# Layer 2's graph attention in one stage with operands in two rounded parts, and layer 0's pseudo-inverse by its symmetry

## The chip, the core and the metric

The kernel runs on one core of one Trainium2 chip. The metric is the time of one execution on the device in microseconds. Three runs of the kernel before took 3585.89, 3587.22 and 3592.23 us, median 3587.22. Five engines work side by side, each through its own instructions in order: TensorE (PE; its weight loads are listed as PEld), VectorE (DVE), ScalarE (ACT), GpSimd (POOL) and SyncE (SP), whose queue starts most DMA transfers. They order themselves by semaphores.

## The reference

A graph of 512 nodes with 512 features goes through four layers, each `x += gnn(norm(x)) + mixer(norm(x))` and then `x += ffn(norm(x))`. Two places are touched here. In layer 0's mixer (8 heads, 256 landmarks) a 256 x 256 matrix per head is inverted by iteration:

```
z = x.T / (max(col) * max(row))          # x: softmax over landmarks
for _ in range(6):
    xz = x @ z
    z = 0.25 * z @ (13*I - xz @ (15*I - xz @ (7*I - xz)))
```

Layer 2's graph attention has four heads of width 512:

```
q, k, v = x @ Wq + bq, x @ Wk + bk, x @ Wv + bv      # (n, 4, 512)
alpha = (q[dst] * k[src]).sum(-1) / sqrt(512)        # per edge
attn = softmax over the edges into dst
x_attn = segment_sum(attn * v[src], dst) + x @ Wskip + bskip   # (n, 2048)
h = x_attn @ Wlin + blin + x_attn[:, :512]
return layernorm(h) * gamma + beta
```

The kernel holds the edges as a dense 512 x 512 matrix of counts (`edges_to`), adds a large negative mask where it is zero, and multiplies the exponentials by the counts.

## The kernel before

The program is a chain of stages. Each `Stage` is a block with a queue of instructions for every engine, and ends with all engines meeting; semaphores are handed out anew. 512 features lie as 4 chunks of 128 partitions, and PSUM has eight banks of 128 x 512 float32.

`pinv_stage` keeps eight heads, one to a bank. A step is a loop body of 48 TensorE groups (`PE_STEP`): the product XT·Z for the eight heads; a turn (four 128 x 128 transposes a head) of its copy XZ; twice the product XZT·Q; the product ZT·Q; and a turn of Z. VectorE makes Q as a constant matrix less the bank (constants 7, 15 and 13 on the diagonal) after the first, second and third product, and copies the turned Z into ZT; ScalarE copies XZ, XZT and Z out of the banks. Each engine goes head by head, so that TensorE has seven other heads between what it makes and what it needs.

`layer2_gnn` begins with `prepare` (norm of x into xn, its transpose xnT; SP issues the first weight loads there). Then for each of four heads there are three stages: `g2_qkv` (`products_stage`: q, k and v, 12 tiles over eight banks; ScalarE adds the bias of q and k, VectorE that of v), `g2_attention` (`softmax_stage`: scores, mask and maximum, exponential, weighing, transposes), and `g2_values` (attention times v and x times Wskip, 8 pairs to a tile, into the four chunks of the head in xT). Weight loads of a stage are issued at the start of the stage before. Last come `g2_lin` (xT times Wlin, 16 pairs to a tile), `g2_first` (16 transposes that bring the first 512 columns back and add them) and the norm. All products are float32, recorded as two matmuls each.

`split_product` (L161) is what the expert layers and others use: each operand is rounded to float32r (high) and the rest is kept in a second tile (low), and a product is three matmuls, high x high, high x low, low x high.

## Time and profile before

| | |
|---|---|
| median of three runs | 3587.22 us |
| profiled execution | 3585.39 us |
| its span, first to last instruction | 3583.7 us |
| mean granted TensorE clock | 0.888 |
| busy PE / DVE / ACT / POOL | 2978.4 / 1872.0 / 1174.6 / 653.7 us |
| pseudo-inverse | about 476 to 868 us, its loop 490 to 868 |
| layer 2's graph attention, first product to the norm's start | 1869.4 to 2315.0 us |

Times are from the span's start. A row of the timeline is a run of equal instructions: start, time to the end of the last, engine, line, operation, output and inputs, count, and in brackets the idle time before with what ended it. A float32 matmul appears as two. The time of one matmul there reaches to the end of its pipeline, so the pace is read from starts. The granted clock is a share of 2.4 GHz; 0.5 is 1.2 GHz.

### The profile page before, as it was taken

What the parts mean: (1) busy time and instruction counts of PE and PEld (TensorE: products, weight loads), DVE (VectorE), ACT (ScalarE), POOL (GpSimd) and SP (SyncE); (2) the same over time, 40 slices, a digit from 0 to 9 for tenths busy, and PEclk for the clock granted to TensorE, in tenths of its full rate; (3) what the DMA queues carried; (4) which work ended last, traced back from release to release, by engine and by line L of the source; (5) the groups of instructions that cost most, each with busy time, mean ns of one, the idle gap of its engine ahead of it and who ended that gap; (6) DMA issues with size and microseconds to landing.
All of it is one profiled execution on the core that took longest, in us unless ns stands there. A gap on an engine that the chain in (4) does not pass through costs nothing. (4 is left out here: it accounts for less than half of the span.)

```text
span 3583.7 us, 33610 instructions
## 1 busy us (share of the span) xinstructions
PE 2978.4 (83%) x11466; PEld 1961.2 (55%) x11466; DVE 1872.0 (52%) x3088; ACT 1174.6 (33%) x1991; POOL 653.7 (18%) x394
## 2 busy tenths in 40 slices
PE   8897889999769978799979999776979999985503
PEld 3432358887358844578854444345656777743201
DVE  7454453333568832579851111124656766735496
ACT  0132232222358820258841111011226666611200
POOL 3352000000045530136540000000012333200000
PEclk9998879998789988799989999976989999997756
DMA  3201000000169931469961111011232222220100
GB/s 128 79 5 38 0 1 0 0 0 0 59 260 387 387 124 50 158 228 381 385 249 42 40 47 59 6 56 41 100 109 75 80 82 83 71 85 0 38 0 12
DMA packets 104932, 353.75 MB, mean 99 GB/s; under 512 B 13536, under 2 KB 27744, under 8 KB 79584
## 3 DMA queue, kind: packets, MB, share of 16 engines
q1 hardware_dynamic: 86944, 305.92, 22.7%
q0 software_dynamic: 17856, 46.16, 4.5%
q8 instruction: 72, 1.18, 0.1%
q14 instruction: 60, 0.49, 0.0%
HBM read 327.79 MB, written 24.25 MB: 98 GB/s over the span
## 5 line engine op out<-in xcount | busy, mean ns | idle before, releaser
L157 PE MATMUL banks<-pool 128*128 128x256 f32 (+4 forms) x2936 | 869.5, 456 | 62.4 <-PEq L143 40.4
L157 PEld LDWEIGHTS banks<-pool 128*128 128x128 f32 (+2 forms) x2936 | 535.2, 195 | 360.6 <-issue 299.4
L1618 DVE TENSOR_TENSOR f_experts_low<-f_raw,f_experts_high 128x2048 fp32r<-128x2048 f32 x128 | 384.8, 3043 | 84.7 <-ACT f_experts_high L1562 84.7
L1562 ACT CAST f_experts_high<-f_raw 128x2048 fp32r<-128x2048 f32 x192 | 366.6, 1915 | 118.2 <-PE banks L168 87.2
L1474 POOL TENSOR_TENSOR f_experts_low<-f_raw,f_experts_high 128x2048 fp32r<-128x2048 f32 x64 | 329.8, 5155 | 277.3 <-ACT f_experts_high L1562 277.2
L266 POOL TENSOR_TENSOR x<-x,branches 128x512 f32<-128x512 f32 x16 | 19.7, 1259 | 1463.8 <-POOLq L143 983.4
L157 PE MATMUL banks<-xnT,pool 128*128 128x512 f32 x560 | 254.9, 613 | 30.2 <-DMA pool<-in_m_Wqkv 24.4
L166 PE MATMUL banks<-f_experts_high,f_experts_x_high 128*128 128x512 f32 x544 | 217.3, 399 | 8.5 <-DVE f_experts_low L1618 7.1
L168 PE MATMUL banks<-f_experts_high,f_experts_x_low 128*128 128x512 f32 x544 | 214.1, 394 | 0.0
L167 PE MATMUL banks<-f_experts_low,f_experts_x_high 128*128 128x512 f32 x544 | 213.3, 392 | 0.0
L2202 PEld LDWEIGHTS banks<-g3e_messages,g3e_weighted_one_hots 128*128 128x128 f32 x840 | 159.4, 190 | 81.9 <-issue 67.4
L2202 PE MATMUL banks<-g3e_messages,g3e_weighted_one_hots 128*128 128x256 f32 x840 | 204.1, 379 | 0.0
L157 PEld LDWEIGHTS banks<-xnT,pool 128*128 128x128 f32 x560 | 109.6, 197 | 171.7 <-issue 145.7
L155 PE MATMUL banks<-ident,pool 128*128 128x128 f32 x200 | 39.6, 361 | 181.3 <-PEq L143 180.3
L829 DVE SCALAR_TENSOR_TENSOR pool<-banks,scores 128x512 f32<-128x512 f32 x144 | 99.6, 692 | 165.2 <-PE banks L157 165.2
L2243 ACT ACTIVATE g3e_weighted_one_hots<-g3e_one_hots,g_edge_rows 128x128 f32<-128x128 f32 x560 | 175.0, 389 | 5.8 <-DVE g3e_one_hots L2268 5.7
L2147 POOL DMA_INDIRECT pool<-node_table,g_edge_rows x96 | 98.2, 1023 | 427.4 <-SPq L143 219.3
L498 POOL DMA_INDIRECT sorted_edge_rows<-branches,dst_i x128 | 125.7, 982 | 169.4 <-SPq L143 77.1
L2049 DVE TENSOR_TENSOR g_v<-banks,g_rows 128x512 f32<-128x512 f32 x16 | 11.1, 692 | 258.9 <-PE banks L157 258.9
L2200 PE MATMUL banks<-g3e_messages,g3e_weighted_one_hots 128*128 128x512 f32 x280 | 145.8, 602 | 0.0
L2282 DVE TENSOR_TENSOR g3e_hidden_parts<-exps,g3e_hidden_parts 64x512 fp32r<-64x512 f32 x105 | 72.4, 690 | 136.4 <-ACT g3e_hidden_parts L2238 136.4
L157 PE MATMUL banks<-pool,xnT 128*128 128x512 f32 x320 | 139.1, 592 | 0.0
(424 smaller groups left out, 4673.2 us busy)
## 6 DMA issues: line engine op xcount, KB each, us to landing
f_raw<-in_f_pieces SPq DMA_DIRECT2D x192, 1024.0 KB, 7.7
pool<-in_f_W SPq DMA_DIRECT2D x32, 512.0 KB, 4.3
pool<-in_m_Wqkv SPq DMA_DIRECT2D x9, 1024.0 KB, 7.8
slot_rows<-xnT SPq DMA_DIRECT2D x2, 3840.0 KB, 19.7
branches<-slot_rows SPq DMA_DIRECT2D x30, 256.0 KB, 8.1
expert_rows<-branches SPq DMA_DIRECT2D x30, 256.0 KB, 8.2
pool<-in_g_Wq SPq DMA_DIRECT2D x4, 1024.0 KB, 5.8
pool<-in_g_Wk SPq DMA_DIRECT2D x4, 1024.0 KB, 8.0
```

The lines of the kernel that those rows point to most:

```text
L157: last = nc.tensor.matmul(out, left, right, start=(j == 0), stop=(j == n - 1))
L166: nc.tensor.matmul(out, left, right, start=start and j == 0, stop=False)
L167: nc.tensor.matmul(out, left, right_low, start=False, stop=False)
L168: last = nc.tensor.matmul(out, left_low, right, start=False, stop=stop and j == n - 1)
L498: core.nc.gpsimd.indirect_dma_start(out=core.sorted_rows, out_offset=bass.IndirectOffsetOnAxis(ap=core.dst_i[:, t:t + 1].bitcast(U32), axi ...
L829: nc.vector.scalar_tensor_tensor(out=Q[:, h], in0=bank(h), scalar=-1.0, in1=matrix, op0=ALU.mult, op1=ALU.add).then_inc(vec, 1)
L1474: nc.gpsimd.tensor_tensor(flat(low[n % RING][:]), raw[n % RAW][:], flat(high[n % RING][:]).bitcast(F32), ALU.subtract).then_inc(split_pool, 1)
L1562: nc.scalar.copy(flat(high[n % RING][:]), raw[n % RAW][:]).then_inc(high_ready, 1)
L1618: nc.vector.tensor_tensor(flat(low[n % RING][:]), raw[n % RAW][:], flat(high[n % RING][:]).bitcast(F32), ALU.subtract).then_inc(split, 1)
L2200: nc.tensor.matmul(scalars, hot[:, lane, 0, :], whole[:, 0:BANK], start=j == 0, stop=j == GROUP - 1)
L2202: last = nc.tensor.matmul(vectors[:, 0:2 + m:1 + m, :], hot[:, lane, m + 1, :], by_m[:, m:4:3 - m, :], start=False, stop=False, skip_group ...
L2243: last = nc.scalar.activation(hot[:, k % LANES, m, :], mark[:, k % 4, :], ACT.Copy, scale=y[m][:, k, :])
```

## The change

In `pinv_stage` A = X·Z is taken as its own transpose. The turn of XZ goes, and the fifteen constant with it: with A·A formed once, Q = 7I - A is multiplied by A·A, and -15A + 13I is added by VectorE. `PE_STEP` is 40.

In `layer2_gnn` the stages between `prepare` and the norm become one, `heads_stage`. Its order is a list of items: q, k, s (scores), t (transposes), x (values with skip), v, l (the head's part of the last product), with t, x and l of a head behind the scores of the next. Every product but the transposes goes by `split_product`. Units of all items but l turn through banks 4 to 7; l adds up over the heads in banks 0 to 3. Weights come as 20 pieces of a megabyte into three raw buffers, are rounded by ScalarE and subtracted by VectorE into two pairs. GpSimd makes the low part of v, and adds the identity to four blocks of the first piece of Wlin, which replaces `g2_first`. The twelve-section pool isn't opened there; three tiles that are free in this layer serve as raw buffers, xnT after x is split.

```diff
@@ pinv_stage
-    PE_STEP, V_STEP, A_STEP = 48, 32, 24
+    PE_STEP, V_STEP, A_STEP = 40, 32, 24
-            for matrix, value in ((seven, 7.0), (fifteen, 15.0), (thirteen, 13.0)):
+            for matrix, value in ((seven, 7.0), (thirteen, 13.0)):
 # VectorE, a step
-                for j, matrix in enumerate((seven, fifteen, thirteen)):
-                    for h in range(HEADS):
-                        dve.wait_ge(made, s * PE_STEP + (0, 16, 24)[j] + h + 1)
-                        nc.vector.scalar_tensor_tensor(out=Q[:, h], in0=bank(h), scalar=-1.0, in1=matrix, ...)
+                for h in range(HEADS):
+                    dve.wait_ge(act_, s * A_STEP + 8 + h + 1)
+                    nc.vector.scalar_tensor_tensor(out=Q[:, h], in0=A[:, h], scalar=-1.0, in1=seven, ...)
+                for h in range(HEADS):
+                    dve.wait_ge(made, s * PE_STEP + 8 + h + 1)
+                    nc.vector.scalar_tensor_tensor(out=A[:, h], in0=A[:, h], scalar=-15.0, in1=thirteen, ...)
+                for h in range(HEADS):
+                    dve.wait_ge(made, s * PE_STEP + 16 + h + 1)
+                    dve.wait_ge(vec, s * V_STEP + 16 + h + 1)
+                    nc.vector.tensor_tensor(A[:, h], bank(h), A[:, h], ALU.add).then_inc(vec, 1)
 # TensorE, a step
                     multiply(h, XT, Z)
                 for h in range(HEADS):
                     pe.wait_ge(act_, s * A_STEP + 8 + h + 1)
-                    pe.wait_ge(vec, s * V_STEP + 8 + h + 1)
-                    turn(h, XZ)
+                    multiply(h, A, A)
                 for h in range(HEADS):
                     pe.wait_ge(act_, s * A_STEP + 16 + h + 1)
-                    multiply(h, XZT, Q)
-                for h in range(HEADS):
-                    pe.wait_ge(vec, s * V_STEP + 16 + h + 1)
-                    multiply(h, XZT, Q)
+                    pe.wait_ge(vec, s * V_STEP + 8 + h + 1)
+                    multiply(h, B, Q)
                 for h in range(HEADS):
                     pe.wait_ge(vec, s * V_STEP + 24 + h + 1)
-                    multiply(h, ZT, Q)
+                    multiply(h, ZT, A)
...
@@ new: HeadPlan and heads_stage
+        self.items = [("q", 0), ("k", 0), ("s", 0), ("v", 0)]
+        for n in range(1, G2_HEADS):
+            self.items += [("q", n), ("k", n), ("s", n), ("t", n - 1), ("x", n - 1), ("v", n), ("l", n - 1)]
+        self.items += [("t", G2_HEADS - 1), ("x", G2_HEADS - 1), ("l", G2_HEADS - 1)]
...
 # SyncE: pieces are the weights of q, k, v, x, l in that order
+            for p, (kind, n) in enumerate(plan.pieces):
+                if p < len(first_loads):
+                    continue
+                if p < G2_RAW:
+                    sp.wait_ge(x_split, 4)
+                else:
+                    sp.wait_ge(w_split, p - G2_RAW + 1)
+                landed[p] = core.load(sp, raw[p % G2_RAW], source)
 # TensorE
+            for kind, n in plan.items:
+                if kind in "qkvxl":
+                    pe.wait_ge(w_split, p + 1)
+                if kind == "q" and n == 0:
+                    pe.wait_ge(x_split, 4)
+                if kind == "s":
+                    pe.wait_ge(freed, plan.units["k", n, 3] + 1)
+                if kind == "l":
+                    pe.wait_ge(freed, plan.units["x", n, 3] + 1)
+                for i in range(4):
+                    if kind != "l":
+                        if u >= 4:
+                            pe.wait_ge(freed, u - 3)
...
+                    if kind == "t":
+                        pe.wait_ge(weighed, 4 * n + i + 1)
+                        ... four transposes of exps
+                    if kind == "x":
+                        split_product(nc, bank(u), [(parts(weight, c, block), parts(x, c, everything)) for c in range(4)], stop=False)
+                        if i == 0:
+                            pe.wait_ge(v_split, 4 * n + 4)
+                            pe.wait_ge(freed, plan.units["t", n, 3] + 1)
+                        last = split_product(nc, bank(u), [(parts(v, c, block), parts((a_high, a_low), c, everything)) for c in range(4)], start=False)
 # ScalarE; high_weights(p) waits for the last product with piece p - 2
+            for load in params:
+                load().wait(act)
+            high_weights(0)
+            for c in range(4):
+                round_x(c)
+            high_weights(1)
+            for kind, n in plan.items:
+                for i in range(4):
+                    if kind in "qktx":
+                        round_unit(kind, n, i)
+                    if kind == "s":
+                        expo(n, i)
+                    if kind == "v":
+                        round_v(n, i)
+                if kind in "qkvxl" and plan.piece((kind, n)) + 2 < len(plan.pieces):
+                    high_weights(plan.piece((kind, n)) + 2)
 # VectorE
+            low_weights(0)
+            for c in range(4):
+                split_x(c)
+            low_weights(1)
+            for kind, n in plan.items:
+                for i in range(4):
+                    if kind in "qktx":
+                        split_unit(kind, n, i)
+                    if kind == "s":
+                        shift(n, i)
+                    if kind == "v":
+                        add_v(n, i)
+                    if kind == "x" and n + 1 < G2_HEADS:
+                        weigh(n + 1, i)
+                    if kind == "q" and n == 1:
+                        weigh(0, i)
+                if kind in "qkvxl" and plan.piece((kind, n)) + 2 < len(plan.pieces):
+                    low_weights(plan.piece((kind, n)) + 2)
+            for i in range(4):
+                dve.wait_ge(summed, 4 * (G2_HEADS - 1) + i + 1)
+                nc.vector.tensor_tensor(core.branches[:, i, :], core.bank(i), rows[:, 4, :], ALU.add)
...
@@ layer2_gnn
+        raw = [core.edges_from[:], core.branches[:], core.xnT[:]]
         def issue(sp):
+            L[0] = core.load(sp, raw[0], weights(w["g2_Wq"], (0, DIM)))
             L["cols"] = core.load(sp, cols[:], w["g2_cols"])
-            load_head(0, before_attention)(sp)
+            L[1] = core.load(sp, raw[1], weights(w["g2_Wk"], (0, DIM)))
             L["rows"] = core.load(sp, rows[:], ...)
...
+        heads_stage(core, w, [L[0], L[1]], raw, rows, cols, mask, [lambda: L["cols"], lambda: L["rows"]])
+        norm_turn_stage(core, "g2_norm", core.branches, core.branches, scale=rows[:, 5, :], shift=rows[:, 6, :])
```

`round_unit` is ScalarE's rounding of a bank into the high tile, `split_unit` VectorE's bank less that (which frees the bank), `shift` scale, mask and maximum of a unit of scores, `weigh` counts, sum, reciprocal and division, `low_weights` the raw piece less its high part, and `add_v` the bias of v.

## Rows read from the trace of the kernel before

**Rows 1.** The page's head: the span and the engines' busy time.
```profile
span 3583.7 us, 33610 instructions
PE 2978.4 (83%) x11466; PEld 1961.2 (55%) x11466; DVE 1872.0 (52%) x3088; ACT 1174.6 (33%) x1991; POOL 653.7 (18%) x394
```
**Rows 2.** Windows: stretch, length, busy PE, PEld, DVE, ACT, POOL, clock, DMA, GB/s.
```profile
490.00:863.00 373.00, 372.56 (x1895) 331.79 (x1896) 126.43 (x193) 84.77 (x152) 0.00 (x0) 0.99 0.00 0
1869.40:2314.90 445.50, 410.69 (x976) 182.67 (x976) 71.42 (x136) 56.68 (x97) 0.00 (x0) 0.96 0.12 46
1600.00:1850.00 250.00, 241.00 (x1136) 198.42 (x1134) 204.91 (x120) 188.69 (x160) 153.69 (x32) 0.99 0.91 353
1866.50:1873.30 6.80, 5.83 (x13) 3.34 (x14) 1.76 (x4) 1.72 (x4) 0.00 (x0) 0.51 1.06 413
```
**Rows 3.** Timeline of the pseudo-inverse: constants, first copies, the end of a step.
```profile
488.14 0.48 DVE L815 MEMSET scores<- 128x512 f32 x1 [0.17 <-DVE scores L817]
489.19 0.16 DVE L819 TENSOR_TENSOR pinv_tops<-pinv_tops 128x1 f32<-128x1 f32 x1
...
498.45 0.59 ACT L843 COPY pool<-banks 128x512 f32<-128x512 f32 x1 [1.14 <-DVE pool L829]
...
551.10 3.66 PE L862 MATMUL banks<-ident,pool 128*128 128x128 f32 x32
...
554.59 5.78 PE L157 MATMUL banks<-pool 128*128 128x256 f32 x26
```
**Rows 4.** Timeline of the graph attention: first products, gaps, last product, the norm's start.
```profile
1869.44 29.52 PE L157 MATMUL banks<-xnT,pool 128*128 128x512 f32 x64 [0.92 <-PEq L143]
...
1967.76 27.70 PE L157 MATMUL banks<-xnT,pool 128*128 128x512 f32 x64 [1.03 <-PEq L143]
...
2220.75 0.66 PE L155 MATMUL banks<-ident,exps 128*128 128x128 f32 x4 [3.29 <-DVE exps L410]
...
2222.98 1.11 PE L155 MATMUL banks<-ident,exps 128*128 128x128 f32 x4 [1.57 <-DVE exps L410]
...
2255.29 55.17 PE L157 MATMUL banks<-pool 128*128 128x512 f32 x128 [1.03 <-PEq L143]
...
2314.98 0.69 DVE L291 BATCH_NORM_STATS2 stats<-g_v 128x6 f32<-128x512 f32 x1 [0.32 <-PEq L143]
```
**Rows 5.** Timeline of TensorE in layer 1's experts: starts of two groups, twelve apart.
```profile
1728.44 0.39 PE L166 MATMUL banks<-f_experts_high,f_experts_x_high 128*128 128x512 f32 x1
...
1731.16 0.39 PE L166 MATMUL banks<-f_experts_high,f_experts_x_high 128*128 128x512 f32 x1
```
**Rows 6.** Timeline of ScalarE in the first head: its wait for the rows.
```profile
1876.44 0.69 ACT L2046 ACTIVATE pool<-banks,g_cols 128x512 f32<-128x512 f32 x1 [7.29 <-DMA g_rows<-in_g_rows]
```
**Rows 7.** Single lines of the expert layers: count, minimum, median and maximum in ns.
```profile
L1562 ACT CAST f_experts_high<-f_raw x192: 1892/1915/1945, 978.2 to 1832.6; 128x2048 fp32r<-128x2048 f32 x192
...
L1618 DVE TENSOR_TENSOR f_experts_low<-f_raw,f_experts_high x128: 2274/2292/6866, 980.1 to 1823.5; 128x2048 fp32r<-128x2048 f32 x128
...
L1474 POOL TENSOR_TENSOR f_experts_low<-f_raw,f_experts_high x64: 4500/5176/6359, 1027.2 to 1834.7; 128x2048 fp32r<-128x2048 f32 x64
...
L1572 ACT CAST f_experts_x_high<-xnT x4: 613/618/632, 1480.6 to 1526.9; 128x512 fp32r<-128x512 f32 x4
```
**Rows 8.** Groups of instructions in the graph attention: busy, mean ns, idle before.
```profile
L430 ACT ACTIVATE exps<-scores,negmax 128x512 f32<-128x512 f32 x16 | 11.6, 722 | 73.8 <-DVE negmax L398 73.7
...
L2046 ACT ACTIVATE pool<-banks,g_cols 128x512 f32<-128x512 f32 x16 | 11.0, 687 | 50.8 <-PE banks L157 43.5 <-DMA g_rows<-in_g_rows 7.3
...
L393 DVE SCALAR_TENSOR_TENSOR scores<-banks,pool 128x512 f32<-128x512 f32 x16 | 11.0, 690 | 26.8 <-PE banks L157 26.8
L398 DVE TENSOR_REDUCE negmax<-scores 128x1 f32<-128x512 f32 x16 | 11.0, 686 | 0.5
```
**Rows 9.** Timeline of the last head: weighing of one unit, first operation and its transposes.
```profile
2210.55 0.68 DVE L405 TENSOR_TENSOR exps<-exps,edges_to 128x512 f32<-128x512 f32 x1
...
2212.92 0.66 PE L155 MATMUL banks<-ident,exps 128*128 128x128 f32 x4 [0.30 <-DVE exps L410]
```

More of the change, by code:

```diff
@@ L787, in pinv_stage @@
     big = lambda first: core.wpool[:, first * 4096:(first + 1) * 4096].rearrange("p (h c n) -> p h c n", h=HEADS, c=2)
-    XZ, XZT, Q = big(3), big(4), big(5)
+    A, B, Q = big(3), big(4), big(5)
     with ExitStack() as local, Stage(core, "pinv") as st:
-        seven, fifteen, thirteen = (core.scores[:, j, :].rearrange("p (c n) -> p c n", c=2) for j in range(3))
+        seven, thirteen = (core.scores[:, j, :].rearrange("p (c n) -> p c n", c=2) for j in range(2))
         tops = local.enter_context(nc.sbuf_tensor("pinv_tops", [P, 8], F32))
@@ L2000, in layer1_gnn, with __init__, piece @@
         products_stage(core, "g1_out", tiles(), finish, params=[lambda: L["rows"]], ordered=True)
+G2_HEADS = 4
+G2_RAW = 3
+class HeadPlan:
+    def __init__(self):
+        self.items = [("q", 0), ("k", 0), ("s", 0), ("v", 0)]
+        for n in range(1, G2_HEADS):
+            self.items += [("q", n), ("k", n), ("s", n), ("t", n - 1), ("x", n - 1), ("v", n), ("l", n - 1)]
+        self.items += [("t", G2_HEADS - 1), ("x", G2_HEADS - 1), ("l", G2_HEADS - 1)]
+        self.units, self.rounded_units, self.pieces = {}, {}, []
+        for kind, n in self.items:
+            if kind != "l":
+                for i in range(4):
+                    self.units[kind, n, i] = len(self.units)
+                    if kind in "qktx":
+                        self.rounded_units[kind, n, i] = len(self.rounded_units)
+            if kind in "qkvxl":
+                self.pieces.append((kind, n))
+    def piece(self, item):
+        return self.pieces.index(item)
@@ L2003, in layer2_gnn @@
 def layer2_gnn(core, w):
     nc = core.nc
-    heads = 4
     with ExitStack() as local:
-        core.open_pool(local, 12)
         def sb(name, shape):
             return local.enter_context(nc.sbuf_tensor("g2_" + name, shape, F32))
-        rows, cols = sb("rows", [P, 7, 512]), sb("cols", [P, 48])
-        v, turned = sb("v", [P, 4, 512]), sb("attention", [P, 4, 512])
-        xT = core.section(8, 16, 512)
-        Wq, Wk, Wv, Wskip = (core.section(j) for j in range(4))
-        qT, kT, mask, h = core.section(4), core.section(5), core.section(6), core.section(7)
-        L = {}
-        def load_head(n, names):
-            def issue(sp):
-                for name, dst in (("g2_Wq", Wq), ("g2_Wk", Wk), ("g2_Wv", Wv), ("g2_Wskip", Wskip)):
-                    if name in names and n < heads:
-                        L[name, n] = core.load(sp, dst, weights(w[name], (n * DIM, (n + 1) * DIM)))
-            return issue
-        before_attention, after_attention = ("g2_Wq", "g2_Wk", "g2_Wv"), ("g2_Wskip",)
+        rows, cols, mask = sb("rows", [P, 7, 512]), sb("cols", [P, 48]), sb("mask", [P, 4, 512])
@@ L2069, in finish_out @@
-        def finish_out(t, e, ps, chain):
-            return nc.vector.tensor_tensor(v[:, t, :], ps, rows[:, 4, :], ALU.add)
-        products_stage(core, "g2_lin", linear_tiles(xT, Wlin, "V", [lambda: L["lin"]]), finish_out)
-        def finish_first(t, e, ps, chain):
-            return nc.vector.tensor_tensor(v[:, t, :], ps, v[:, t, :], ALU.add)
-        products_stage(core, "g2_first", [Tile([(P, c * P, (c + 1) * P, [(xT[:, c, i * P:(i + 1) * P], None)]) for c in range(CHUNKS)], "V")
-                                          for i in range(TILES)], finish_first)
@@ L2077, in layer2_gnn @@
-        norm_turn_stage(core, "g2_norm", v, core.branches, scale=rows[:, 5, :], shift=rows[:, 6, :])
+        heads_stage(core, w, [L[0], L[1]], raw, rows, cols, mask, [lambda: L["cols"], lambda: L["rows"]])
+        norm_turn_stage(core, "g2_norm", core.branches, core.branches, scale=rows[:, 5, :], shift=rows[:, 6, :])
 MUL = 128
```

193 lines of the change are left out of this document (159 added, 34 removed).

## The prediction

> **What bounds the kernel now.** I read the page's head first, then the engines by stage, then each stage in order of time, then the prices of single operations. The head shows one program of 3583.7 us in which TensorE is busy 83% [rows 1]; the profiled execution took 3585.39 us, 1.7 us around its span and 1.83 us under the median of 3587.22 us, so my sum is made on 3585.39 and the median gets 1.83 us more. By stages, the pseudo-inverse (490 to 863 us) has TensorE busy 372.6 of 373.0 us at clock 0.99, and layer 2's graph attention (1869.4 to 2314.9) 410.7 of 445.5 us at 0.96, with VectorE at 71 us and ScalarE at 57 us [rows 2]. So in both stages time is what TensorE issues, plus, in the second, the gaps between its stages.
>
> **The pseudo-inverse.** A step is four products and two turns over eight heads. A turn is 3.49 us from its first transpose to the next product's first matmul (551.10 to 554.59) [rows 3]. The change has four products (XT·Z, A·A, B·Q, ZT·A) and one turn, in each of six steps: 6 x 3.49 = 20.9 us go, if nothing is late in their place. What the turn's wait was, A·A's now is: the copy of A[h] out of its bank, 0.59 us [rows 3]. It is issued when product h ends, and A·A(h) comes seven products later; the last one's copy has seven products too. B and Q are ready likewise, since eight heads are 55.2/4 = 13.8 us of TensorE (a step of 62.2 less two turns). VectorE gets 32 operations of about 0.69 us a step, as before, 22 of 58 us; the two that touch A in turn have those 13.8 us between them. What ends last stays TensorE's queue. Before the loop one constant of three goes: memset and two multiplies, 488.14 to 489.19, 1.05 us [rows 3]. Right after it VectorE goes on without idle time, so GpSimd's maximum was there by then, and how long before isn't shown: between 0 and 1.05 us; I take 0.5. Pseudo-inverse: 21.4 us less. Bounds: 0, if each A·A waits as long as the turn took, and 22.
>
> **The attention stage: the products.** Counted in units of 4 chunks into one 512-wide bank, a head has q 4, k 4, scores 4, v 4, attention times v together with the skip product 8, and its part of the last product 4: 28, and 112 in all. Before, each such unit is 8 records (float32 runs as two records a matmul); 128 of them take 55.17 us [rows 4], 0.431 each, 3.43 a unit by starts. The new unit is 12 rounded matmuls. The expert layers run the same helper: twelve go from 1728.44 to 1731.16 us [rows 5], 2.72 us, and the next twelve 2.73; I take 2.73. Products: 112 x 2.73 = 305.8 us in place of 384. The 16 last transposes (the first 512 columns added to the result) go, since the identity is added to a block of the weight by GpSimd.
>
> **The stage's start.** Before, TensorE starts at 1869.44 [rows 4]. Now it needs the four pieces of x split. ScalarE first waits for both parameter loads; the rows landed at 1876.44 behind three weights [rows 6], and now stand behind two. A megabyte at 413 GB/s [rows 2] is 2.5 us, so 1873.9. Then ScalarE rounds the first weights, 1.915; VectorE takes the low part, 2.292 [rows 7], and then four low parts of x at 0.69 [rows 8], ScalarE's four roundings at 0.618 [rows 7] lying beside it: 1873.9 + 1.9 + 2.3 + 2.75 = 1880.9, and with the handing over 1881.0, 11.6 us after the old start. Bounds of the landing: not waited for at all (4.5 us better) and as late as before (2.5 worse). The clock starts low in both; in the old first head that cost 29.52 - 27.70 = 1.8 us against the second head's same 64 records [rows 4], and I charge 1.8 again.
>
> **Its gaps.** In order, a steady head is q, k, scores, then the previous head's transposes (t) and output (x), v, and the previous head's last product (l). Each bank has to go through ScalarE (high part) and VectorE (low part) before it is used again, four units later, which is 10.9 us, against 0.27 + 0.69 + 0.69 [rows 8]; the 0.27 is my estimate from the end of a matmul's slot to its reader's start, a recorded 0.39 less the slot of 0.227 [rows 5] and 0.1 of handing over. So banks don't hold TensorE within an item. It stops where an item needs the last unit of the one before:
> - scores after k: 0.27 + 0.687 + 0.05 + 0.69 + 0.05 = 1.75 us, four times: 7.0.
> - x after t: ScalarE's order puts the exponential of the scores' last unit ahead of t's first rounding. From the end of scores: 0.27 + 0.69 (scale and mask) + 0.69 (maximum) + 0.72 (exponential) + 0.59 (round t) + 0.69 (low part), with 0.2 of handing over: 3.85 us, in which the sixteen transposes (1.8) lie. Three times: 11.6. The other three t units follow each 0.7 us and are ready 2.1 us later, within x's first 2.73 us, the skip product.
> - The last t comes after l, and there the rounding of the last weights (1.92) and its low part (2.29) stand in front on both queues: 0.27 + 1.92 + 2.29 + 0.69 + 0.1 = 5.3 us.
> - The last l after x: 1.75. Then 0.27 + 0.69 + 0.33 to the norm's start, 1.3.
>
> What hides the rest: five weights a head, each 1.9 us on ScalarE and 2.3 on VectorE, have a whole product of 10.9 us, since two are held; the longest queue ahead of one is after x (x's last low part, the 2.3 us of weighing from 2210.55 to 2212.92 [rows 9], then the subtraction), done 6.3 us after x and needed at 10.9. If GpSimd's v splits slow it as in the expert layers, where that subtraction has a maximum of 6.866 [rows 7], 4.6 us more would just not fit. After q of the second head VectorE also weighs the first: four times (0.7 + 2.3) from 5.7 us after v, then a weight, done 20 us after v, where k ends at 21.8. A piece's load waits until the piece three before it is subtracted, and its rounding until the piece two before it is multiplied: three products, 33 us, for a megabyte (2.5 us at the rate above, and the way). On SP's queue a load stands behind the one of the piece before, whose condition is always the earlier. GpSimd's low part of v, a quarter of 5.18 us a unit [rows 7], is read two or more products later. VectorE's sum for a head is 5 x 2.29 + 16 x 0.69 + 4 x 1.38 + 4 x 0.69 + 4 x 2.3 = 40 us, half of TensorE's 78.
>
> **The clock.** With the long gaps of the old attention it falls: four transposes take 0.66 us at 2220.75 after 3.29 us of idle time, and 1.11 at 2222.98, after 1.57 us more [rows 4]. The new gaps are shorter and lie between dense products; one fall in the stage, 1.8 us, is my value, none to nine the bounds (0 to 16 us).
>
> **Sum.** 11.6 + 1.8 + 305.8 + 7.0 + 11.6 + 5.3 + 1.75 + 1.3 + 1.8 = 347.9 us from 1869.44 to the norm's start, which was at 2314.98 [rows 4]: 445.5 before, so 97.6 less. With 21.4: 119.0. 3585.39 - 119.0 = 3466.4, by the median 3468.
>
> **The rivals.**
> 1. A shorter pitch (3452 us). In the expert layers, where the 0.227 us is from, DMA is busy 91% and the other engines 61 to 82% [rows 2]; the float32 records are two passes each, 55.17/128/2 = 0.2155 us a pass [rows 4], beside little of that. If the difference is from there, 1344 x (0.2275 - 0.2155) = 16 us more go. Against it: the starts of the expert layers' matmuls are even, as if by a fixed cost. Chance 0.10. The Trainium skill, "TensorE: Matmul & The Clock Gate", section "Back-to-back issue gap", gives N/2.4 + 2.5 ns, 216 ns at 512 columns; by it the sum would be an estimated 290 us of products and this rival's time, but the trace's rounded matmuls don't agree with it, by 5%.
> 2. The gaps let the clock fall each time (3485 us). Nine gaps at 1.8 us, 16 in all, in place of one: 14.4 more, and 2.5 for late rows. For it: the old attention fell in each of four heads; against: the expert layers keep 0.99 over 250 us with waits among them [rows 2]. Chance 0.14.
> 3. The pseudo-inverse gains nothing (3489 us): A·A waits for copies as the turn did. Against it: seven products of cover. Chance 0.03. Much the same time comes if the attention's weights come late by 1 us in each of 20.
> 4. Slower. VectorE's in-order queue isn't beside TensorE but in its way: each unit's low part waits behind a weight's or a weighing, TensorE waits at the fourth bank. With all 4 x 40 = 160 us uncovered, 3468 + 160 = 3628. It decides from 119 of the 160, three quarters. Against it: in the expert layers VectorE is busy 82% and TensorE still 96% [rows 2], with the same helper and fewer banks. Chance 0.03.
>
> **How the numbers follow.** Forecast 3468 us, chance 0.70, its own range 3458 to 3480 (4.5 better and 2.5 worse at the start, 1.8 for the clock, 0.5 at a constant, some 5 to 8 for gaps mis-sized). To hold 8 in 10 it takes in rivals 1 and 2 and most of 3: 3448 to 3500. Faster by over 0.2% (7 us, about what this measurement tells from no change) covers the forecast and rivals 1 to 3; I give it 0.96. Within 0.2% would take a partial rival 4: 0.01. Slower 0.03.
>
> **What would show it.** The pseudo-inverse: 192 in place of 384 transposes, a step of 58.7 us between the same lines (62.2 before), TensorE without idle time. The attention: 1344 rounded matmuls at starts 0.227 apart, first at about 11.6 us after the norm's last copy; idle before scores of 1.7 us after the low part of k, and before x of 2 us; VectorE at some 165 us in a stage of 348. Wrong it is if TensorE's waits on VectorE in that stage sum to over 40 us, if the pitch isn't 0.227, or if the granted clock in it is under 0.93.

## The result and the profile after

The changed kernel took 3454.11 us (median of four runs, 3453.20 to 3455.30), the kernel before 3586.70 us (median of four): a ratio of 0.9627, with a 95% interval of 0.9611 to 0.9644. The change is -132.6 us where -119.0 was forecast, and the time lies 14 us under the forecast of 3468 and inside the range. The profiled execution took 3453.20 us.

The page's head, which answers to [rows 1]:

```profile
span 3449.6 us, 34132 instructions
PE 2851.5 (83%) x11706; PEld 2012.2 (58%) x11706; DVE 1961.8 (57%) x3169; ACT 1224.3 (35%) x2015; POOL 680.2 (20%) x414
```

The span is 134.1 us shorter. Laid beside each other, operation by operation, the two traces put that in six places: +1.9 us ahead of the first reduction of the pseudo-inverse (code that is the same), -21.6 from there to the first product of the stage behind it (391.53 us before, 369.95 after), -9.9 in that stage behind it, +0.6 from there to layer 2's norm, -100.1 from layer 2's norm to the norm behind its graph attention (454.55 to 354.42), and -5.0 in all that follows (1268.64 to 1263.67). The two touched stages give 121.7 us, within 3 us of the forecast; 14.9 us come from two pieces whose code is the same.

Windows after (stretch, length, busy PE, PEld, DVE, ACT, POOL, granted clock, DMA share, GB/s): the pseudo-inverse's loop, the stage behind it, the graph attention, and the stage behind that:

```profile
490.00:843.40 353.40, 352.22 (x1703) 311.56 (x1704) 127.63 (x195) 89.75 (x152) 0.00 (x0) 0.99 0.00 0
848.50:938.40 89.90, 68.72 (x240) 35.75 (x240) 44.94 (x138) 31.21 (x98) 1.29 (x2) 0.80 0.08 30
1840.40:2185.00 344.60, 317.63 (x1408) 261.06 (x1408) 160.44 (x220) 101.88 (x121) 22.89 (x20) 0.97 0.17 58
2185.90:2313.20 127.30, 88.23 (x288) 53.51 (x288) 48.40 (x93) 15.15 (x23) 1.33 (x2) 0.78 0.13 44
```

The second and fourth of these stretches in the kernel before:

```profile
868.20:968.00 99.80, 79.61 (x240) 39.84 (x240) 45.49 (x137) 31.19 (x98) 1.28 (x2) 0.70 0.08 28
2315.00:2445.70 130.70, 90.66 (x288) 54.66 (x288) 48.40 (x93) 15.18 (x23) 1.30 (x2) 0.75 0.12 43
```

The first and third rows of after answer to [rows 2]: TensorE has 1.2 us of idle time in the loop, and in the attention VectorE now has 160 us in place of 71 while TensorE stays busy 92% at clock 0.97. In the untouched stretches TensorE's matmuls are the same in number before and after, VectorE's and ScalarE's times agree within 0.6 us, and TensorE takes 10.9 and 2.4 us less at a mean granted clock of 0.80 against 0.70, and 0.78 against 0.75.

The pseudo-inverse, TensorE's timeline at the turn that is left, in two steps, which answers to [rows 3] (start, time to the end of the last, engine, line, operation, operands, count):

```profile
548.91 3.66 PE L869 MATMUL banks<-ident,pool 128*128 128x128 f32 x32
...
607.66 3.66 PE L869 MATMUL banks<-ident,pool 128*128 128x128 f32 x32
...
611.16 0.38 PE L157 MATMUL banks<-pool 128*128 128x256 f32 x1
```

And the group of all transposes there (busy, mean ns, idle before):

```profile
L869 PE MATMUL banks<-ident,pool 128*128 128x128 f32 x192 | 21.9, 273 | 0.0
```

A step takes 607.66 - 548.91 = 58.75 us, the turn left in it 3.50 as each had before, and nothing is idle before the 192 transposes.

The attention's start: ScalarE, VectorE and TensorE (in brackets the idle time and what ended it), which answers to [rows 6] and the first of [rows 4]:

```profile
1843.74 1.90 ACT L2150 CAST g2h_weights_high<-edges_from 128x2048 fp32r<-128x2048 f32 x1 [3.58 <-DMA g_rows<-in_g_rows]
...
1845.78 2.29 DVE L2197 TENSOR_TENSOR g2h_weights_low<-edges_from,g2h_weights_high 128x2048 fp32r<-128x2048 f32 x1 [6.47 <-ACT g2h_weights_high L2150]
1847.99 2.49 DVE L2201 TENSOR_TENSOR g2h_x_low<-xnT,g2h_x_high 128x512 fp32r<-128x512 f32 x4
...
1850.62 0.77 PE L166 MATMUL banks<-g2h_x_high,g2h_weights_high 128*128 128x512 f32 x1 [11.09 <-DVE g2h_x_low L2201]
1851.19 0.63 PE L167 MATMUL banks<-g2h_x_low,g2h_weights_high 128*128 128x512 f32 x1
1851.61 0.63 PE L168 MATMUL banks<-g2h_x_high,g2h_weights_low 128*128 128x512 f32 x1
```

By the old program the stage's first product would stand at 1840.45 here (1869.44 less the 28.99 us by which the norm ahead of it is earlier); the stage's start is counted from there. The chain is the forecast one: rows land, the first weights are rounded, their low part, four low parts of x. At the low clock the first rounded matmuls start 0.42 apart, later 0.227.

What TensorE waited for in the stage (total, times, longest):

```profile
PE banks L166 <- DVE g2h_x_low L2201: 11.1, 1, 11.1
PE banks L166 <- DVE g2h_q_or_attention_low L2208: 8.7, 4, 3.3
PE banks L166 <- DVE g2h_k_or_out_low L2212: 7.9, 5, 1.7
```

27.7 us in all: the start, four times t's last low part, four times the low part of k and once that of the output. The longest of the second row is the last t, TensorE's timeline there:

```profile
2143.52 1.91 PE L2123 MATMUL banks<-ident,g2h_exps 128*128 128x128 f32 x16
2148.70 0.76 PE L166 MATMUL banks<-g2h_x_high,g2h_weights_high 128*128 128x512 f32 x1 [3.27 <-DVE g2h_q_or_attention_low L2208]
2149.26 0.63 PE L167 MATMUL banks<-g2h_x_low,g2h_weights_high 128*128 128x512 f32 x1
...
2151.39 0.44 PE L166 MATMUL banks<-g2h_x_high,g2h_weights_high 128*128 128x512 f32 x1
2151.68 0.39 PE L167 MATMUL banks<-g2h_x_low,g2h_weights_high 128*128 128x512 f32 x1
```

The rows at 0.42 us apart are at the low clock, and this is the stage's only fall of the clock after its start: six starts from 2148.70 to 2151.39 take 2.69 us where 6 x 0.227 would be 1.36.

The last output and the norm's start on VectorE, which answers to the last of [rows 4]:

```profile
2184.87 0.69 DVE L2263 TENSOR_TENSOR branches<-banks,g_rows 128x512 f32<-128x512 f32 x1 [2.03 <-PE banks L168]
2185.86 0.69 DVE L291 BATCH_NORM_STATS2 stats<-branches 128x6 f32<-128x512 f32 x1 [0.30 <-PEq L143]
```

And single lines of VectorE and GpSimd (count, minimum, median, maximum in ns), for [rows 7]:

```profile
L2197 DVE TENSOR_TENSOR g2h_weights_low<-edges_from,g2h_weights_high x7: 2284/2292/2293, 1845.8 to 2136.0; 128x2048 fp32r<-128x2048 f32 x7
...
L2079 POOL TENSOR_TENSOR g2h_v_low<-exps,g2h_v_high x16: 1293/1306/1311, 1891.4 to 2134.3; 128x512 fp32r<-128x512 f32 x16
```

GpSimd's quarter of 5.18 us came out at 1.31, and the subtraction that was as slow as 6.87 us in the experts is never over 2.29 in the seven shown here.

### The profile page after: what moved, and what is told of

Its sections match the earlier page's. It is cut to its first block and busy times, and to the rows that moved or that the text cites. A ratio compares the mean times of both kernels' runs of the same rounds, so it can differ in the third digit from the quotient of the medians.

```text
span 3449.6 us, 34132 instructions
## 1 busy us (share of the span) xinstructions
PE 2851.5 (83%) x11706; PEld 2012.2 (58%) x11706; DVE 1961.8 (57%) x3169; ACT 1224.3 (35%) x2015; POOL 680.2 (20%) x414
## 3 DMA queue, kind: packets, MB, share of 16 engines
q8 instruction: 75, 1.23, 0.1%
## 5 line engine op out<-in xcount | busy, mean ns | idle before, releaser
L157 PE MATMUL banks<-pool 128*128 128x256 f32 (+4 forms) x2680 | 753.4, 441 | 55.9 <-PEq L143 35.1
L157 PEld LDWEIGHTS banks<-pool 128*128 128x128 f32 (+2 forms) x2680 | 484.8, 194 | 293.0 <-issue 233.0
L231 ACT COPY pool<-banks 128x512 f32<-128x512 f32 x27 | 15.8, 586 | 365.1 <-PE banks L155 259.8
L155 PEld LDWEIGHTS banks<-ident,pool 128*128 128x128 f32 x184 | 30.1, 194 | 193.1 <-issue 182.1
L615 PE MATMUL banks<-hot_src,hot_dst 128*128 128x512 bf16 x512 | 114.2, 386 | 11.5 <-DVE hot_dst L609 11.5
L166 PE MATMUL banks<-f_experts_high,f_experts_hidden_high 128*128 128x512 f32 x272 | 113.6, 417 | 11.6 <-POOL f_experts_low L1478 11.6
L166 PEld LDWEIGHTS banks<-f_experts_high,f_experts_x_high 128*128 128x128 f32 x544 | 103.3, 190 | 30.7 <-DVE f_experts_low L1622 8.4
```

The source lines that it names most:

```text
L157: last = nc.tensor.matmul(out, left, right, start=(j == 0), stop=(j == n - 1))
L166: nc.tensor.matmul(out, left, right, start=start and j == 0, stop=False)
L615: done = nc.tensor.matmul(core.bank(m), hot_dst[:, b, m * P:(m + 1) * P], hot_src[:, b, :], start=first, stop=last, skip_group_check=True)
```

## The experiments

Two theories of the 14.9 us stood against each other. A: the granted clock in stages that hold it only partly depends on when such a stage begins, so any shift ahead of them moves their length. B: the gain belongs to the new program (where its code and data lie, what it leaves behind). The first four kernels, the two halves of the change and two delays, were to tell them apart. Every set of runs has the kernel before beside it (3584.58, 3585.83 and 3587.76 us in the three sets), but the changed kernel was not run again, so a difference to its 3454.11 us is uncertain by some 3 us.

**The pseudo-inverse alone**, the attention as before (the edit as against the changed kernel, shortened):

```diff
-        heads_stage(core, w, [L[0], L[1]], raw, rows, cols, mask, [lambda: L["cols"], lambda: L["rows"]])
+        for n in range(heads):
+            products_stage(core, f"g2_qkv{n}",
...
```

> Only the pseudo-inverse is changed. Both theories: from the first reduction of that stage to the next stage's first product 370.0 us in place of 391.5 (21.6 less; six turns of 3.5 and a constant of about 1). Theory A (12 us of the gain come in stages whose code is the same, because the granted clock there rises earlier or later depending on when they begin): the attention right behind the pseudo-inverse takes about 9 us less as well, and the whole comes to about 3556 us. Theory B (those 12 us belong to the new program as a whole, to where its code and tiles lie): nothing is gained behind the pseudo-inverse, about 3565 us.

Measured 3559.50 us against 3584.58 (ratio 0.9923, 0.9907 to 0.9940). The three timed runs, 3557.60 to 3561.00, are near A's number; the profiled one took 3571.36, near neither. Its window of the stage behind the pseudo-inverse:

```profile
849.40:950.40 101.00, 81.03 (x240) 39.30 (x240) 45.59 (x137) 31.16 (x98) 1.25 (x2) 0.68 0.08 28
```

This execution has the changed kernel's instructions up to here, and its stage is 11.1 us longer than the changed kernel's 89.9, at clock 0.68. The profiled run of this program is 10 to 14 us longer than its other three, and in its profile the low clock of this stage is where such an amount is lost.

**The attention alone**, the pseudo-inverse as before (the edit as against the changed kernel, shortened):

```diff
-    A, B, Q = big(3), big(4), big(5)
+    XZ, XZT, Q = big(3), big(4), big(5)
...
-        PE_STEP, V_STEP, A_STEP = 40, 32, 24
+        PE_STEP, V_STEP, A_STEP = 48, 32, 24
...
```

> Only layer 2's graph attention is changed, the pseudo-inverse is the old one. Both theories: from the norm's last copy to the closing norm's start about 345 us in place of 445.5, 100 less. Theory A: the attention behind the pseudo-inverse keeps its old 47 us (the 9 us aren't gained there), 4 to 5 us less behind layer 2's attention, about 3482 us in all. Theory B: 12 us beyond the 100 also here, about 3475.

Measured 3486.45 us against 3584.58 (0.9725, 0.9709 to 0.9742). The stage behind the pseudo-inverse took 99.9 us at clock 0.70, as before; norm to norm the attention took 356.40 us, 98.2 less. The halves sum to -25.1 - 98.1 = -123.2, not -132.6: the gain behind the pseudo-inverse isn't the attention's program.

**A delay by three idle memsets** in the changed kernel (what they write is overwritten):

```diff
+            for _ in range(3):
+                chain(nc.vector.memset(seven, 0.0))
             for matrix, value in ((seven, 7.0), (thirteen, 13.0)):
```

> The changed kernel with three more memsets of 0.52 us each at the head of the pseudo-inverse, so that all behind it begins 1.6 us later. Theory A: the time moves by something other than 1.6 us, by up to 11, and the difference stands in the attention right behind the pseudo-inverse, with another pattern of the granted clock. Theory B: 1.6 us slower, 3455.7, with the same durations everywhere behind.

The memsets start 0.66 us apart in the trace (488.09, 488.74, 489.40 us), so they are 2.0 us of VectorE's time and not 1.6, and six are 4.0.

Measured 3468.19 us: 14 us more than the changed kernel's 3454.11 (the kernel before, run beside each, was 2 us apart). The window behind the pseudo-inverse:

```profile
849.90:949.30 99.40, 79.50 (x240) 39.52 (x240) 45.30 (x138) 31.09 (x98) 1.29 (x2) 0.70 0.08 28
```

Of the 14.1 us of span, 9.5 are here; the attention took 1.5 more and what is behind it 1.7, and the rest lies outside these three. B has little room for that: the program is the same but for three memsets.

**A delay by six idle memsets** (the same line with `range(6)`):

> As before it with six memsets, 3.1 us. Theory A: again a difference other than the delay itself, between -3 and +12 us, in the stages that start on a low clock. Theory B: 3.1 us slower, 3457.2.

Measured 3460.54 us, +6.4: this time the stage behind the pseudo-inverse kept its 89.9 us at clock 0.80, and the part behind the attention took 1268.69 us, 5.0 more, the length it had before. So the two pieces are won and lost separately, and not in proportion to the delay, which speaks against B.

**The delays in the kernel before**, the sharper test, since its program has nothing of the change:

```diff
+            for _ in range(3):
+                chain(nc.vector.memset(seven, 0.0))
             for matrix, value in ((seven, 7.0), (fifteen, 15.0), (thirteen, 13.0)):
```

> The kernel before, unchanged but for three idle memsets of VectorE at the head of the pseudo-inverse (1.6 us later start of all that follows). Theory A (the granted clock of the stages behind depends on when they begin): the untouched stage behind the pseudo-inverse, from its first product (868.16 before) to its norm, can get up to 10 us shorter or stay as it is, so 1.6 us of added work gives from -9 to +2 us in the total. Theory B (the 10 us there belong to the new program): 1.6 us longer and nothing else.

Measured 3581.15 us (seven runs, 3574.08 to 3585.37) against 3587.76: a ratio of 0.9979, 0.9966 to 0.9993. The old kernel gets faster by work that does nothing, by 0.2%: the interval stays under 1, though single runs overlap with those of the kernel before (3578.13 to 3593.54). The profiled run, 3574.08 us, is the fastest of the seven, so it shows more than the median does; its window behind the pseudo-inverse is as long as the changed kernel's:

```profile
872.60:962.50 89.90, 68.82 (x240) 36.18 (x240) 44.86 (x138) 31.13 (x98) 1.30 (x2) 0.80 0.09 29
```

With six memsets (`range(6)`):

> The kernel before with six such memsets (3.1 us). Theory A: the stage behind the pseudo-inverse takes either of the two lengths seen so far, some 10 us apart, so -7 to +4 us in the total. Theory B: 3.1 us longer and nothing else.

Measured 3587.67 us (ratio 1.0002, 0.9990 to 1.0014). The stage took 95.3 us at clock 0.74: neither of the two lengths that I had expected, but one between. B's 3.1 us more lie inside this interval, so the total decides nothing here. And with twelve:

> The kernel before with twelve such memsets (6.3 us). Theory A: at one of the three delays of this series at least, the stage behind the pseudo-inverse takes the shorter length (some 10 us less), so -4 to +7 us in the total here. Theory B: 6.3 us longer and nothing else, as at the other two delays.

Measured 3588.30 us (1.0001, 0.9991 to 1.0012), the stage 91.2 us at 0.80; B's 6.3 us more lie outside the interval. Last, twelve in the changed kernel:

> The changed kernel with twelve such memsets (6.3 us). Theory A: the stage behind the pseudo-inverse takes one of its two lengths and the stages behind layer 2's attention one of theirs (5 us apart), so +6 to +21 us in the total, not evenly with the delay (1.6 us gave +14, 3.1 us gave +6). Theory B: 6.3 us longer and nothing else.

Measured 3467.34 us (three runs, 3462.66 to 3471.67), +13.2, the stage 97.3 us at 0.72. Together, one profiled execution each; the stage's 240 matmuls and the instructions behind the attention are the same in all:

| kernel | stage behind the pseudo-inverse, us | its granted clock | the clock falls, us after its first product begins | all behind the attention, us |
|---|---|---|---|---|
| before | 99.8 | 0.70 | 1.44 | 1268.6 |
| before, 3 memsets | 89.9 | 0.80 | 2.20 | 1262.4 |
| before, 6 | 95.3 | 0.74 | 1.23 | 1268.7 |
| before, 12 | 91.2 | 0.80 | 2.67 | 1265.6 |
| attention alone | 99.9 | 0.70 | 1.45 | 1264.6 |
| pseudo-inverse alone | 101.0 | 0.68 | 2.74 | 1268.7 |
| after | 89.9 | 0.80 | 2.52 | 1263.7 |
| after, 3 memsets | 99.4 | 0.70 | 1.57 | 1265.4 |
| after, 6 | 89.9 | 0.80 | 2.29 | 1268.7 |
| after, 12 | 97.3 | 0.72 | 2.01 | 1265.4 |

The fourth column is read from windows like these, of the kernel before and of the changed one:

```profile
868.16:869.60 1.44, 1.44 (x13) 1.44 (x14) 0.00 (x0) 0.00 (x0) 0.00 (x0) 1.00 0.06 11
869.60:896.90 27.30, 26.15 (x82) 17.28 (x82) 9.12 (x27) 6.24 (x20) 0.00 (x0) 0.50 0.00 0
896.90:954.94 58.04, 49.53 (x138) 19.04 (x138) 33.61 (x106) 23.67 (x77) 0.00 (x0) 0.82 0.00 1
...
848.50:851.02 2.52, 2.52 (x23) 2.52 (x23) 0.00 (x0) 0.00 (x0) 0.00 (x0) 1.00 0.02 7
851.02:874.90 23.88, 22.74 (x72) 14.72 (x70) 9.11 (x27) 6.23 (x20) 0.00 (x0) 0.50 0.00 0
874.90:926.10 51.20, 41.52 (x142) 16.97 (x141) 33.36 (x107) 23.69 (x77) 0.00 (x0) 1.00 0.00 1
```

TensorE comes into the stage from the dense pseudo-inverse, 2.2 us idle, at the full clock (1.00, 2.4 GHz), which falls to 0.50 (1.2 GHz) within the first product. Where the fall comes 2.20 to 2.67 us into the stage, the stage takes 89.9 to 91.2 us; where it comes after 1.23 to 2.01 us, 95.3 to 99.9; after 2.74 us, in a single execution, 101.0. The four kernels below, which have the changed kernel's code up to this stage, fit: falls at 2.55 to 2.62 us, 89.9 to 90.6 us. So in fourteen executions, of either program, the length goes by the place of this fall. The third rows show what an early fall brings with it: behind the low stretch the changed kernel has the full clock for 51 us, the kernel before a mean of 0.82 over 58.

A holds in this form and B falls: the old program with three memsets has the changed kernel's length, and the changed one with three memsets the old length. "Two lengths" was too simple, and the start counted from the span's beginning doesn't decide it: the pseudo-inverse alone began this stage at 849.4 us, its clock fell 2.74 us later, and it took 101.0 us; another kernel of this series (below, the low parts twice) began it at 849.3, its clock fell 2.57 us later, and it took 90.0. The order was found in the finished traces, one execution of each kernel; no run was forecast by it.

The other four kernels try the attention stage itself; its expected sizes are best seen in the stage, since the rest can move 10 us.

**Two of the three rounded matmuls** (the left operand's low part times the right one's high part is left out; shown is the new helper against `split_product`, and all products of the stage call it):

```diff
-        nc.tensor.matmul(out, left, right_low, start=False, stop=False)
-        last = nc.tensor.matmul(out, left_low, right, start=False, stop=stop and j == n - 1)
+        last = nc.tensor.matmul(out, left, right_low, start=False, stop=stop and j == n - 1)
```

> The changed kernel with two of each pair's three rounded matmuls in layer 2's attention: the low part of the left operand times the high part of the right one is left out (896 matmuls in place of 1344); everything that ScalarE, VectorE and GpSimd do stays. Theory 1, the stage is what TensorE issues and the other engines lie beside it: 448 x 0.227 = 101.6 us go from the stage of 344.6 us, which then takes about 243 us, and VectorE's 160 us still fit. Theory 2, each unit waits for its roundings (the fourth rival of the prediction): the stage keeps most of its length, over 300 us. In total theory 1 gives about 3352 us, give or take 12 us for the stages behind.

Measured 3355.44 us; norm to norm 261.45 us against 354.42, 93.0 less of the 101.6. TensorE's waits there:

```profile
PE banks L2037 <- DVE g2h_k_or_out_low L2221: 11.3, 5, 5.0
PE banks L2037 <- DVE g2h_x_low L2210: 11.1, 1, 11.1
PE banks L2037 <- DVE g2h_q_or_attention_low L2217: 8.7, 4, 3.3
PE banks L2037 <- DVE g2h_q_or_attention_low L2221: 1.8, 2, 1.0
```

32.9 us against 27.7, so 5.2 of the missing 8.6 us are new waits; behind the longest of them, 5.0 us, the clock was low once more (starts 0.43 us apart up to 1908.97), and the rest isn't accounted for. Theory 1 holds in the main: the stage is what TensorE issues, and with a third of it gone VectorE begins to show.

**Float32 products in the new order** (one float32 matmul of the high parts for the three; the low parts are made but don't enter; one of the calls is shown):

```diff
-                        last = split_product(nc, bank(u), [(parts(weight, c, block), parts(x, c, everything)) for c in range(4)])
+                        last = whole_product(nc, bank(u), [(parts(weight, c, block), parts(x, c, everything)) for c in range(4)])
```

> The changed kernel with the same merged order of heads and projection and the same splits, but each pair's three rounded matmuls replaced by one float32 matmul of the high parts (the low parts are still made and not read). It tells the gain of the rounded products from that of the merged order. From the trace of before, a unit of eight float32 records takes 3.43 us where twelve rounded ones take 2.72: 112 x 0.71 = 79.5 us more than the changed kernel's stage, 424 us, if the rounding is what gains and the order is worth the other 20 us of the 100. If the order is worth most of the gain, the stage stays under 380 us.

Measured 3534.26 us (0.9855, 0.9830 to 0.9880); norm to norm 434.42 us, 80.0 more than the changed kernel (79.5 expected) and 20.1 less than before. So of the 100 us in this stage 80 are the rounded products and 20 the rest of the change: the merged order, and the sixteen transposes at the end that are gone.

**VectorE's low weights twice** (a line added ahead of the old subtraction):

```diff
                 dve.wait_ge(w_rounded, p + 1)
+                chain(nc.vector.tensor_tensor(w_low[p % 2][:], raw[p % G2_RAW], w_high[p % 2][:].bitcast(F32), ALU.subtract))
```

> The changed kernel with VectorE's low part of each weight piece of layer 2's attention computed twice: 20 more subtractions of 2.29 us, 46 us more of VectorE's queue (160 to 206 us), nothing else. If the queue lies beside TensorE as the prediction has it, only those that are waited for show: the first piece (2.3 us at the start) and the last (2.3 us ahead of the last transposes), about 4.6 us in the stage, 349 us. If VectorE's queue is in TensorE's way, up to 46 us. Between the two: a few places where a subtraction stands ahead of a unit's low part, some 10 to 20 us.

Measured 3465.76 us, +11.7; norm to norm 366.51 us, +12.1: more than the 4.6 of a queue that lies wholly beside TensorE, far less than 46. TensorE's waits:

```profile
PE banks L166 <- DVE g2h_x_low L2202: 13.4, 1, 13.4
PE banks L166 <- DVE g2h_k_or_out_low L2213: 11.3, 5, 5.0
PE banks L166 <- DVE g2h_q_or_attention_low L2209: 11.0, 4, 5.6
```

The timeline of VectorE, and of TensorE behind it, at the longest wait of the second row:

```profile
1921.31 2.29 DVE L2197 TENSOR_TENSOR g2h_weights_low<-xnT,g2h_weights_high 128x2048 fp32r<-128x2048 f32 x1
1923.62 2.29 DVE L2198 TENSOR_TENSOR g2h_weights_low<-xnT,g2h_weights_high 128x2048 fp32r<-128x2048 f32 x1
1925.84 2.72 DVE L2213 SCALAR_TENSOR_TENSOR g2h_k_or_out_low<-banks,g_cols,g2h_k_or_out_high 128x512 fp32r<-128x512 f32 x4
...
1928.61 0.80 PE L166 MATMUL banks<-g2h_k_or_out_high,g2h_q_or_attention_high 128*128 128x512 f32 x1 [4.96 <-DVE g2h_k_or_out_low L2213]
1929.20 0.63 PE L167 MATMUL banks<-g2h_k_or_out_low,g2h_q_or_attention_high 128*128 128x512 f32 x1
```

The start and the last t cost 2.3 us more each, as expected, and a third place 3.3: in the second head, behind the weighing of the first, the subtraction stands ahead of k's four low parts, and the scores wait 4.96 us. That sums to 8.0; behind the long waits the clock is low again (starts 0.43 apart), and TensorE is busy 321.6 us in the stage in place of 317.6, the other 4.

**Three waits less**, as a better version:

```diff
-            for load in params:
-                load().wait(act)
+            params[0]().wait(act)
...
-                    if kind == "s":
+                    if kind == "s" and (i < 3 or n == 0):
...
+                if kind == "t" and n + 1 < G2_HEADS:
+                    expo(n + 1, 3)
+                if (kind, n) == ("t", G2_HEADS - 1):
+                    high_weights(len(plan.pieces) - 1)
...
```

(VectorE's queue is changed likewise: rows waited for later, the last low weights behind the last t.)

> The changed kernel with three waits of layer 2's attention taken away: at the start ScalarE and VectorE wait for the columns' parameters alone, VectorE for the rows only behind the first weights' low part; the exponential of the scores' last unit stands behind the roundings of the transposes for the second to fourth head; and the last weights are rounded and subtracted behind the last transposes. By the changed kernel's trace: 3.6 us of ScalarE's idle time at the start, 3 x 1.4 us ahead of the skip and output products (of TensorE's waits of 3.3 us there), and 3 us ahead of the last transposes: 11 us, a stage of 334 us in place of 344.6. If other operands are late in place of those, 0 to 5 us. In total 3443 us if the stages behind keep their clock; by the theory that their clock depends on when they begin, that can be 10 us off either way.

Measured 3442.02 us (3439.64 to 3443.22), a ratio to before of 0.9598, 0.9579 to 0.9616, and 12 us under the changed kernel; norm to norm 342.35 us, 12.1 less. TensorE's waits:

```profile
PE banks L166 <- DVE g2h_k_or_out_low L2215: 7.9, 5, 1.7
PE banks L166 <- DVE g2h_x_low L2204: 7.8, 1, 7.8
PE banks L166 <- DVE g2h_q_or_attention_low L2211: 1.5, 4, 0.4
```

10.5 us of waits are gone, 3.3 at the start and 7.2 at t, and with the last t's wait its fall of the clock. Nothing else came late in their place.

## Why the prediction was right, and what it lacked

**The pseudo-inverse**: 21.4 us less were forecast, 21.6 measured. Six turns at 3.49 us went, and TensorE has no idle time: A·A's wait was covered by the seven products, as argued. The constant was worth more than the 0.5 that I took: from the last reduction to the use of the maximum it is 2.46 us in place of 3.65, so 1.2. Some 0.5 us were lost elsewhere in the stage.

**The attention**: 97.6 us less were forecast, 100.1 measured. By its terms: the start was 10.2 us and not 11.6 (1850.62 - 1840.45), because the rows were there 3.3 us after the stage's start (1843.74) and not 4.5. Scores after k took 6.3 us and not 7.0. The four waits on t were 8.7 us, with four times 1.9 of transposes in front of them 16.3, where 16.9 were forecast. The last product after x took 1.7 as forecast, the fall of the clock 1.3 and not 1.8. The cold start (nine starts from 1850.62 to 1854.58, 3.96 us in place of 2.04) cost 1.9, the products 112 x 2.72 = 304.6. With the end's 1.3 that is 343.6 of the measured 345.4 us (1840.45 to the norm at 2185.86); 1.8 us I can't assign. No term was off by more than 1.4 us. This execution is the shortest of five with the same attention code: the other four (attention alone, and the three delays of the changed kernel) took 355.7 to 356.4 us from norm to norm, 98.2 to 98.8 less than before and nearer to the forecast. In the three delayed ones the clock's one fall lasted twice as long.

**The pitch and rival 1**: the rounded matmuls start 0.227 us apart here too:

```profile
1906.14 0.39 PE L166 MATMUL banks<-g2h_x_high,g2h_weights_high 128*128 128x512 f32 x1
1906.37 0.39 PE L167 MATMUL banks<-g2h_x_low,g2h_weights_high 128*128 128x512 f32 x1
1906.59 0.39 PE L168 MATMUL banks<-g2h_x_high,g2h_weights_low 128*128 128x512 f32 x1
```

DMA is busy 17% in this stage against 91% in the experts [rows 2], and the other engines 7 to 47% against 61 to 82%, so the 5% over half of a float32 record's 0.431 us isn't from that load; the shorter pitch fell. That rival 1's time, 3452 us, lies nearer to the measured 3454 than the forecast does is chance: its 16 us were to come from this pitch, and none did. The Trainium skill, "TensorE: Matmul & The Clock Gate", section "Back-to-back issue gap", gives for 512 columns 131 ns from matmul to matmul in a sustained stream at the full clock, and by its formulas for a single one's gap 216 ns (N/2.4 + 2.5, the one that the prediction took) and 427 at the low clock (N/1.2). The rows at the low clock agree with the last (1851.19 to 1851.61, 0.42 us); the 0.227 us at the full clock agree with neither of the others.

**Rivals 2 and 3** fell by the windows: clock 0.97 with one fall, and no idle time in the pseudo-inverse; none of TensorE's waits in the attention is put down to a weight. **Rival 4** fell by the size, but its mechanism is there: with 46 us more on VectorE the queue shows at just the place that the prediction had as tightest (the second head's k, 20 us of work where 21.8 were to be had), and costs 3.3 us and a fall of the clock.

**What it lacked** was in the sum: everything outside the two stages was taken to keep its time. 14.9 us of the span's 134.1 came from there. The step that failed is that only the clock within the touched stages was weighed (one fall, 1.8 us), and not that of the stages behind them, which hold their clock only partly: 0.70 in the one and 0.75 in the other before. That this is the cause, and not the new program, is shown by the delays: the old kernel itself gets the shorter stage by three idle memsets, and the changed one loses it by the same. For the stage behind the pseudo-inverse (9.9 of the 14.9 us) the trace also shows what the start counts against, the place at which the clock falls: 1.44 us into the stage before, 2.52 after. What sets that place stays open, and so does the order behind the attention (5.0 us), where only the higher clock is shown. That the 14.9 us were a gain is luck: with three memsets ahead of it the changed kernel lost 14 us and stood at 3468.19, on the forecast. The Trainium skill, "TensorE: Matmul & The Clock Gate", section "What's actually happening", says that the chip's watch over TensorE's activity runs free and doesn't begin anew with a kernel, and so one kernel can change its clock at another point in another run. The trace agrees as far as it goes: in six executions of the same code up to that stage the clock fell 2.52 to 2.74 us into it, and that was enough for 89.9 and 101.0 us.

## What to carry to other kernels

Where a stage keeps the low clock for part of its time (a mean granted clock of 0.7 to 0.8), its length can move by a tenth when something ahead of it is shifted by a microsecond or two (89.9 to 99.8 us here), so a change is judged by the stages that it touches, and the total gets an allowance for the others: here 15 us on 3450. Which of two changes made together paid is read stage by stage from a kernel with one of them undone, and not by adding up totals: the halves here sum to 123.2 us, the whole is 132.6.
In a stage whose engine is nearly always busy, the waits left are few and each can be traced to an operand: three of them, moved behind work that is needed earlier, gave 12 us.

## What had not been expected of the hardware

Three idle memsets, 2.0 us of VectorE's time, made the old kernel faster, 3581.15 us against 3587.76. The same 240 matmuls took 68.7 us of TensorE at a mean granted clock of 0.80 and 81.0 us at 0.68, and the stage around them 89.9 to 101.0 us, with lengths between as well; a difference of 0.07 us in where the clock fell (2.67 and 2.74 us into the stage) stands beside 91.2 and 101.0 us. In the changed kernel's attention a wait of 3.27 us behind 1.9 us of transposes was followed by the low clock, and the waits of 1.6 to 1.8 us were not.
